# The turn of the inverse sums behind both halves of the value products, and the output product behind the next unit's turn

## What was changed

In TensorE's program for the node rounds, the turn of the inverse sums of the step before (`inverses(i - 1)`) moves from between the two halves of the value products to behind the second one, and that step's output product (`output(i - 1)`) moves from ahead of the turn of unit 0 of the present step to behind it. In VectorE's program for round 0, the widening of the first step's inverse sums (`widen(0)`) moves two units ahead. No instruction is added or removed. The last step's own tail, behind the loop, is as it was.

```diff
--- before.py
+++ after.py
@@ -1132,14 +1132,14 @@
                 r_scores(i, 1)
                 if i > TT:
                     r_values(i - 1, 0)
+                    r_values(i - 1, 1)
                     inverses(i - 1)
-                    r_values(i - 1, 1)
                 if i == TT:
                     keep_busy(2, 5)
                 r_scores(i, 2)
+                turn(i, 0)
                 if i > TT:
                     output(i - 1)
-                turn(i, 0)
                 r_scores(i, 3)
                 if i + 1 < STEPS:
                     queries(i + 1)
@@ -1801,7 +1801,7 @@
                     node_biases()
                 if s == TAKE_OUT_BIASES_AT:
                     out_biases()
-                if s == len(units) - 4:
+                if s == len(units) - 6:
                     widen(0)
                 if s == len(units) - 3:
                     inverse(0)
```

## The program it belongs to

```python
for c in range(6):                       # nodes
    nsrc = min(c + 1, 5)
    snode = c - nsrc
    in_q, in_k, in_v = (c - 1, snode, snode + nsrc // 2)
    q = ew[c, 0] * (nodes[in_q] @ We[eq] + be[eq])
    k = ew[c, 1] * (nodes[in_k] @ We[ek] + be[ek])
    v = ew[c, 2] * (nodes[in_v] @ We[ev] + be[ev])
    o = _mha(q, k, v, Wq[c], Wk[c], Wv[c], Wo[c])    # scores, softmax, context, @ wo
    nodes[c] = act_w[c] * o + q
out = _layernorm(nodes[5], ln_g, ln_b)
```

## Baseline

| what | value |
|---|---|
| median of 3 runs | 269.7 us (269.48 to 271.81) |
| span of the profiled execution, slowest core | 267.4 us |
| spans of the 8 cores | 264.8 to 267.4 us |
| busy TensorE (matmul) | 246.1 us, 92% |
| busy VectorE | 199.3 us, 75% |
| busy ScalarE | 177.8 us, 66% |
| busy GpSimd | 106.5 us, 40% |
| TensorE's share of the chain that ended last | 64% |
| its lines in that chain: scores (L963), turns (L979), values (L1004) | 10%, 8%, 6% |

### Its profile

How to read it: one execution, slowest core, us unless ns; L and a number is a source line. 1 busy time by engine, 2 the same in 40 slices (tenths; PEclk the granted TensorE clock), 3 DMA queues, 4 the chain that set the end, 5 groups by cost and what they waited for, 6 DMA issues and landing times.

```text
span 267.4 us, 5873 instructions; the slowest of 8 cores (264.8 to 267.4 us)
## 1 busy us (share of the span) xinstructions
PE 246.1 (92%) x2005; PEld 185.9 (70%) x2005; DVE 199.3 (75%) x492; ACT 177.8 (66%) x507; POOL 106.5 (40%) x184
## 2 busy tenths in 40 slices
PE   2799999999999998899999989998999989898992
PEld 1266556666776576799997867876877868686771
DVE  3568888859776648966649776887787887878874
ACT  2064876777564427478849564778887889887870
POOL 4189943361303396994010000382063443617000
PEclk9999999999999999999999999999999999999998
DMA  6994000000054299500000000000000000000000
GB/s 149 220 311 102 4 1 0 2 1 2 0 154 163 88 307 300 218 2 0 2 1 0 2 0 4 2 0 0 2 4 1 2 0 4 0 4 2 0 1 22
DMA packets 2669, 13.92 MB, mean 52 GB/s; under 512 B 464, under 2 KB 816, under 8 KB 2224
## 3 DMA queue, kind: packets, MB, share of 16 engines
q1 hardware_dynamic: 2640, 13.54, 17.5%
HBM read 13.41 MB, written 0.13 MB: 51 GB/s over the span
## 4 chain that ended last, share of the span: by engine, by line
PE 64%; DMA 11%; DVE 10%; ACT 7%; issue 5%; SPq 1%; POOL 0%; POOLq 0%; DVEq 0%; ACTq 0%
PE ps L963 10%; DMA raw<-in_raw 9%; PE ps L979 8%; PE ps L1004 6%; PE ps L744 5%; PE ps L716 5%; PE ps L727 5%; ACT pq L1332 3%; DMA cst<-in_cst 3%; PE ps L862 3%; DVE r_nm L1715 2%; PE ps L767 2%; PE ps L843 2%; DVE w L1721 2%; PE ps L878 1%
## 5 line engine op out<-in xcount | busy, mean ns | idle before, releaser
L1332 ACT ACTIVATE pq<-ps,r_nm 128x256 f32<-128x256 f32 (+1 forms) x112 | 56.0, 512 | 4.5 <-DVE r_nm L1715 3.3
L1715 DVE TENSOR_REDUCE r_nm<-ps 128x2 f32<-128x512 f32 (+1 forms) x64 | 43.5, 684 | 8.9 <-PE ps L963 8.7
L963 PE MATMUL ps<-kpad,parts 128*128 128x512 f32 x128 | 45.2, 436 | 0.3 <-issue 0.2
L979 PE MATMUL ps<-cst,pq 128*128 128x128 f32 x256 | 39.4, 276 | 5.5 <-DVE w L1721 3.9
L1216 ACT ACTIVATE pq<-ps,nm 128x508 f32<-128x508 f32 x32 | 21.9, 686 | 25.4 <-DVE nm L1535 25.4
L979 PEld LDWEIGHTS ps<-cst,pq 128*128 128x128 f32 x256 | 29.2, 141 | 13.5 <-ACT pq L1332 6.5
L554 POOL TENSOR_SCALAR kpad<-k_hi 32x256 fp32r<-32x256 f32 x40 | 16.2, 406 | 35.6 <-ACT k_hi L1359 32.7
L1338 ACT COPY w<-ps 128x512 f32<-128x512 f32 x32 | 18.9, 590 | 11.8 <-PE ps L979 11.3
L1721 DVE COPY w<-ps 128x512 f32<-128x512 f32 x32 | 21.9, 684 | 2.2 <-PE ps L979 2.0
L1332 ACT ACTIVATION_READ_ACCUMULATOR pq<-ps,r_nm 128x1 f32 x112 | 23.4, 209 | 0.0
L963 PEld LDWEIGHTS ps<-kpad,parts 128*128 128x128 f32 x128 | 19.3, 189 | 3.3 <-issue 3.0
(11 more groups left out here) (250 smaller groups left out, 544.4 us busy)
## 6 DMA issues: line engine op xcount, KB each, us to landing
raw<-in_raw SPq DMA_DIRECT2D x1, 3840.0 KB, 22.8
w<-in_w1T SPq DMA_DIRECT2D x1, 2048.0 KB, 10.0
w<-in_w2T SPq DMA_DIRECT2D x1, 2048.0 KB, 10.1
probs<-in_up SPq DMA_DIRECT2D x2, 512.0 KB, 12.0
w_kvc<-in_kc SPq DMA_DIRECT2D x1, 576.0 KB, 9.2
w_qo<-in_w_qo SPq DMA_DIRECT2D x1, 512.0 KB, 14.5
cst<-in_cst SPq DMA_DIRECT2D x1, 449.0 KB, 7.2
w_kvc<-in_w_kv SPq DMA_DIRECT2D x1, 384.0 KB, 12.4
```

The source lines that it names most:

```text
L963: last = mm(ps[:, score_bank(i, u), :], qs[:, g, 128 * t:128 * t + 128], all_keys(r, part, heads), start=(part == 0), stop=(part == 1))
L979: last = pe.transpose(ps[:, 2 + u % 2, 128 * n:128 * n + 128], pq[:, at % 4, 128 * n:128 * n + 128], ident)
L1332: last = a.activation(pq[:, place % 4, nk * n:nk * n + nk], ps[:, score_bank(i, u), nk * n:nk * n + nk], ACT.Exp, bias=r_nm[:, t, h:h + 1] ...
L1715: v.tensor_reduce(r_nm[:, t, 4 * g + at[0]:4 * g + at[-1] + 1], ps[:, score_bank(i, u), :].rearrange("p (n k) -> p n k", n=len(at)), AX.X, ...
```

## Expected

TensorE was taken to pace even steps, waiting a little for ScalarE and VectorE in odd ones. 269.7 - 0.9 (node rounds) - 0.9 (widening) = 267.9 us, put at 267.5 for a part of 0.34 us; range 265.6 to 269.3.

## Measured

About level: a run takes 0.4% less time than it did.

Over 20 runs each, the changed kernel takes 269.99 us (median, 267.66 to 271.16) and the kernel before 271.41 us (269.48 to 271.98); the 269.7 us told ahead of the prediction was the median of its first three runs. The ratio is 0.996, with a 95% interval from 0.9943 to 0.9978: 0.4% faster, some 1.1 us (the two medians differ by 1.42 us, which lies in that interval). The prediction put it at 2.2 us.

What follows compares the result with a forecast made beforehand.

Steps and rivals of the forecast that it cites:

- joining the two halves of the value products: Node rounds, TensorE: one entry (0.13 us) and one exit (0.21 us) go, 0.34 us a step, at most 3.7 over 11.
- handed back by the chain output product, node copy, queries: Node rounds: most of the 0.34 us a step is lost again, as queries' weights load only after ScalarE's node copy.
- a short wait for the context: Node rounds, output product: taken off 0.44 less 0.34 us, so that the product ends about 0.08 us later.
- The queries were to come 0.1 us earlier: Node rounds, TensorE's next queries product: perhaps 0.1 us earlier, with TensorE idle for the rest of the saving.
- the even steps, forecast some 0.1 us shorter: Node rounds, even steps, where TensorE sets the pace: the queries come perhaps 0.1 us earlier.
- The odd steps, forecast 0.05 us shorter: Node rounds, odd steps: gain only 0.05 us or so, as ScalarE's node copy precedes the third unit's exponentials.
- these steps were to bring 0.9 us: Node rounds, even and odd steps together: counted as 0.08 us a step, 0.9 us in all.
- The widening was put at 0.9 us: Moved widening: takes away TensorE's single 0.9 us wait before the first inverse turn, counted in full.
- The last 0.4 us: Node rounds: likeliest time put at 267.5 instead of 267.9 us, because part of the 0.34 us may come through.
- The named way to a slower time: Node rounds: later output costs each queries product 0.2 us, 2.2 over 11 steps; widening gains nothing; 271.9 us.

## Looking back

### Why the prediction missed

Some terms first. Round 0 is the second layer's cross attention; behind it come the node rounds, in even and odd steps for the two tiles of 128 rows. In a step TensorE makes the scores of its units and turns (transposes) their exponentials, the value products sum the context, the context is multiplied by the turned inverse sums, and the output product follows. ScalarE's node copy takes that out, and the next queries product reads the copy.

The main cause of the measured 0.4%: the widening of round 0's first inverse sums, two units earlier on VectorE, takes 1.13 us of TensorE's waiting away (the stretch from the first to the second half of that step's values went from 8.40 to 7.27 us). With this move alone the kernel took 0.9955 of the time before, and with the two moves in the node rounds alone 0.9995. The node rounds and the stretch ahead of the tail came to 0.0 us together: 0.23 us more over ten steps, 0.20 less in the last stretch.

Point by point:

- That joining the two halves of the value products saves TensorE 0.34 us a step was right: values, inverse turn and the scores behind them took 2.07 us and now take 1.74.
- That most of it is handed back by the chain output product, node copy, queries was right in kind. The size was not, and this is the step that failed: the prediction had the output product end 0.08 us later than before, "0.44 less 0.34, less a short wait for the context". Measured from the start of the values, it ends 2.62 us in (204.28 to 206.90) instead of 2.38 (203.12 to 205.50), 0.24 us later. The prediction took a wait for the context off, and added nothing for the context's later arrival. But with the inverse turn last, the copy of the inverse sums (0.29 us), a gap of 0.11 and the context's product (0.29) all stand behind the values, and the context comes 0.24 us later than before (2.07 against 1.83 us). So the output product's weights load too late to be hidden, and in the chain it takes 0.36 us instead of 0.24. The 0.24 us is then the four transposes less the saving (0.44 - 0.33 = 0.11, as forecast) and this 0.12, which the forecast left out. With the inverse turn moved alone, TensorE waited 0.3 us for the context in every step and the kernel took 1.0058 of the time before. The Trainium skill (VectorE: DVE Perf Modes, section The DRAIN you can't avoid) says that a VectorE instruction that reads what the one before it wrote isn't safe by itself, and names a semaphore between the two as one remedy. The program has that semaphore between copy and product, and the 0.11 us stands there in the trace; no run here leaves it out.
- The queries were to come 0.1 us earlier. That didn't follow even from the forecast's own figures: with the output product and the node copy 0.08 us later, and 0.10 us from the copy's end to the queries' weights, they could come 0.02 us earlier at most. Measured from the start of the values, their weights load 3.07 us in (204.28 to 207.35) instead of 2.88 (203.12 to 206.00), 0.19 us later, and in the chain their products take 0.71 us instead of 0.44.
- So the even steps, forecast some 0.1 us shorter, became 0.05 us longer (7.43 to 7.48): 0.33 us saved, 0.12 lost in the output product and 0.27 in the queries.
- The odd steps, forecast 0.05 us shorter, stayed at 7.34. The row maxima of the third unit (unit 2) did come earlier, 2.66 us behind the start of the values (196.94 to 199.60) instead of 2.87 (195.77 to 198.64). But ScalarE's node copy, now later, stands ahead of that unit's exponentials, and these start 2.91 us in as before (at 199.85 and at 198.68). When the queries read an older node and so waited for no copy, the odd steps stayed at 7.34 us; with the node copy moved behind the exponentials on top of that, they fell to 7.14.
- Together these steps were to bring 0.9 us and brought nothing.
- The widening was put at 0.9 us, from the wait that the profile gives, and brought 1.13. That wait is counted from the modelled end of the scores. Here the following instruction starts ahead of that end once it waits for nothing: the scores last 0.70 us, and from their start to the start of the inverse turn it is now 0.54 us, where it was 157.53 - 155.88 = 1.65.
- The last 0.4 us, for a part of the 0.34 that might come through, rested on no row, and nothing of it came.

The named way to a slower time (the queries 0.2 us later in each step, and nothing from the widening) did not happen: the moved output product alone does cost that (0.2 us a step, ratio 1.008), but the saved weight changes pay for it. The forecast time was also set from a median of 269.7 us over three runs; over 20 it is 271.41. So of the 2.5 us between the forecast 267.5 and the measured 269.99, 1.7 come from that start, which is the chance of three runs, and 0.8 from a gain that was put too high. That the gain was not missed by more is chance too: the widening, put too low, made up for a part of it.

### What to carry to other kernels

Moving a small TensorE instruction behind a larger block saves what TensorE pays for changing its weights' shape (here 0.33 us a step), but whatever other engines do with its result moves out from under that block. Follow that result through every engine to the next instruction of TensorE that needs it, and add the engine times that the block used to hide, before counting the saving. An engine that waits once, for something whose inputs were ready long before, can be the better find: here one line on VectorE brought more than the reordering of eleven steps.

### What the runs showed of the hardware

Two moves that each cost time by themselves (1.6 and 2.2 us) came to nothing together. With the output product right behind the scores, TensorE waited 0.3 us for the context in each step; with four transposes (0.44 us) ahead of it, the profile gives no such wait. What stayed was smaller: weights that load only when their product starts cost 0.12 us at the output product (0.36 against 0.24 us) and 0.27 us at the queries (0.71 against 0.44).

The wait that the profile gives ahead of a TensorE instruction was lower, by 0.2 us, than what its removal brought (0.95 us in the trace before, 1.13 us gained), since the end of the matmul before it is modelled, and here the following one started 0.16 us ahead of it (0.54 us into scores that last 0.70).
